# Expert outputs of a top-2 mixture: scatter with addition into running totals in place of storing both rows and combining them at the end

## What was changed

The gate weights are computed per routing group while routing goes on, and stored as two more columns of `row4` (258 values a row instead of 256): the first choice's weight, and the difference of the second's to it. Each gathered chunk so brings its weights; VectorE computes a `share` per row and multiplies the expert output by it after the bias. The residual `xres` is stored to `total_rows` ahead of the loop, and each chunk is scattered there with addition. A scatter is issued only after the one before has landed, since a node's two rows may lie in neighbouring chunks. Padding rows go to 128 extra rows. At the end three DMAs copy `total_rows` to `out`. The read-back, the combination on VectorE and the 50 output stores are gone.

```diff
-        row4 = dram("row4", [NODES, DIM])
-        done = dram("done", [2 * NODES + MAX_CHUNKS * 128, DIM])
+        row4 = dram("row4", [NODES, DIM + 2])
+        total_rows = dram("total_rows", [NODES + 128, DIM])
...
-                for t in range(TILES):
-                    e.wait_ge(s_out, t + 1)
-                    dst = rows_of(t, out, 1)
-                    for a, b in zip(SPLIT, SPLIT[1:]):
-                        e.dma_start(dst[a:b, :], xres[a:b, t, :]).then_inc(s_out_st, 16)
-                e.wait_ge(s_out_st, 32 * TILES)
+                e.wait_ge(s_out_st, 48)
...
+                e.wait_ge(s_pairs, 16 * len(SIZES))
+                e.wait_ge(s_total, 16 * (TILES + 1))
 
                 def scatter(k):
                     e.wait_ge(s_ytaken, k + 2)
-                    e.indirect_dma_start(done, bass.IndirectOffsetOnAxis(ap=to_i[:, k:k + 1].bitcast(U32), axis=0),
-                                         ybuf[:, k % 4, :], None).then_inc(s_y_st[k % 4], 16)
+                    if k:
+                        e.wait_ge(s_y_st[(k - 1) % 4], 16 * ((k - 1) // 4 + 1))
+                    e.indirect_dma_start(total_rows, bass.IndirectOffsetOnAxis(ap=to_i[:, k:k + 1].bitcast(U32), axis=0),
+                                         ybuf[:, k % 4, :], None, compute_op=ALU.add).then_inc(s_y_st[k % 4], 16)
...
                     if k:
                         e.wait_ge(s_xgtp, k)
+                        e.wait_ge(s_share, k)
...
-                        e.dma_start(row4[t * ROWS:(t + 1) * ROWS, :], xns[u][:, :]).then_inc(s_row4, 16)
+                        e.dma_start(row4[t * ROWS:(t + 1) * ROWS, 0:DIM], xns[u][:, :]).then_inc(s_row4, 16)
+                        e.dma_start(total_rows[t * ROWS:(t + 1) * ROWS, :], xres[:, t, :]).then_inc(s_total, 16)
+
+                def exponents(i):
+                    e.wait_ge(s_gap, i + 1)
+                    gap = gaps[:, routed[i][0]:routed[i][-1] + 1]
+                    e.activation(gap, gap, ACT.Exp).then_inc(s_gexp, 1)
+
+                def store_weights(i):
+                    e.wait_ge(s_weighed, i + 1)
+                    a, b = routed[i][0], routed[i][-1] + 1
+                    e.dma_start(row4.rearrange("(t p) d -> p t d", p=ROWS)[:, a:b, DIM:DIM + 2], pairs[:, a:b, :]).then_inc(s_pairs, 16)
...
                 settle(e)
-                pairs = done[0:2 * NODES, :].rearrange("(t p w) d -> p t (w d)", p=ROWS, w=2)
-                for i in range(GROUPS):
-                    for a, b in zip(SPLIT, SPLIT[1:]):
-                        e.dma_start(token_rows[a:b, i * UNROLL:(i + 1) * UNROLL, :], pairs[a:b, i * UNROLL:(i + 1) * UNROLL, :])\
-                            .then_inc(s_back[i], 16)
+                half = 16 * 97
+                for a, b in ((0, half), (half, 2 * half)):
+                    e.dma_start(out[a:b, :].rearrange("(q r) d -> q (r d)", q=16), total_rows[a:b, :].rearrange("(q r) d -> q (r d)", q=16))\
+                        .then_inc(s_out_st, 16)
+                e.dma_start(out[2 * half:NODES, :], total_rows[2 * half:NODES, :]).then_inc(s_out_st, 16)
...
+                def weigh(i):
+
+                    a, b = routed[i][0], routed[i][-1] + 1
+                    e.wait_ge(s_gexp, i + 1)
+                    ch(e.tensor_scalar(den[:, a:b], gaps[:, a:b], 1.0, None, ALU.add))
+                    ch(e.reciprocal(pairs[:, a:b, 0], den[:, a:b]))
+                    ch(e.scalar_tensor_tensor(pairs[:, a:b, 1], gaps[:, a:b], -1.0, pairs[:, a:b, 0], ALU.add, ALU.mult))
+                    e.sem_inc(s_weighed, 1)
...
                 choose(last)
-                e.sem_inc(s_gap, 1)
+                weigh(before)
+                weigh(last)
                 read_ranks(last)
                 mark_places(last)
...
+                def share(k):
+                    e.wait_ge(s_xg_in, e.snap(16 * k + 16))
+                    e.scalar_tensor_tensor(shares[:, ds(k, 1)], xg[:, DIM + 1:DIM + 2], odd[:, ds(k, 1)], xg[:, DIM:DIM + 1],
+                                           ALU.mult, ALU.add).then_inc(s_share, 1)
+
+                share(0)
...
+                        share(nc.s_assert_within(e.snap(k + 1), 0, MAX_CHUNKS + 1, skip_runtime_bounds_check_because="the number of chunks is at most MAX_CHUNKS"))
                         e.wait_ge(s_down, k + 1)
                         e.wait_ge(s_y_free, k + 1)
-                        e.tensor_tensor(ybuf[:, ds(k % 4, 1), :].rearrange("p a d -> p (a d)"), bank[3][:, 0:DIM],
-                                        b2bc[:, x * DIM:(x + 1) * DIM], ALU.add).then_inc(s_ytaken, 1)
+                        y = ybuf[:, ds(k % 4, 1), :].rearrange("p a d -> p (a d)")
+                        e.tensor_tensor(y, bank[3][:, 0:DIM], b2bc[:, x * DIM:(x + 1) * DIM], ALU.add).then_inc(s_yadd, 1)
+                        e.wait_ge(s_yadd, k + 1)
+                        e.wait_ge(s_share, k + 1)
+                        e.tensor_scalar(y, y, shares[:, ds(k, 1)], None, ALU.mult).then_inc(s_ytaken, 1)
...
-                for t in range(TILES):
-                    e.wait_ge(s_back[t // UNROLL], 32)
-                    x = xres[:, t, :]
-                    ch(e.scalar_tensor_tensor(x, token_rows[:, t, 0:DIM], c1[:, t:t + 1], x, ALU.mult, ALU.add))
-                    e.scalar_tensor_tensor(x, token_rows[:, t, DIM:2 * DIM], c2[:, t:t + 1], x, ALU.mult, ALU.add)\
-                        .then_inc(s_out, 1)
```

More of the change, by code:

```diff
@@ L160, in build_program @@
         ybuf = side_all[:, 2048:3072].rearrange("p (b d) -> p b d", b=4)
-        xg = side_all[:, 3072:3328]
+        xg = side_all[:, 4096:4096 + DIM + 2]
         xgT = side_all[:, 3328:3584].rearrange("p (k n) -> p k n", k=KB)
@@ L1147, in _ @@
                 e.iota(token_no[:, :], [[2 * ROWS, TILES], [1, 2]], base=1, channel_multiplier=2, **kw).then_inc(s_const, 1)
-                e.iota(pad_no[:, :], [[128, MAX_CHUNKS + 2]], base=2 * NODES + 1, channel_multiplier=1, **kw).then_inc(s_const, 1)
+                e.iota(pad_no[:, :], [[0, MAX_CHUNKS + 2]], base=NODES, channel_multiplier=1, **kw).then_inc(s_const, 1)
                 e.wait_ge(s_idx_in, 16)
@@ L1412, in build_program @@
         s_y_free = sem("expert_rows_landed")
-        s_back = [sem(f"token_rows_in{i}") for i in range(TILES // UNROLL)]
+        s_weighed = sem("gate_weights_ready")
+        s_pairs = sem("gate_weights_stored")
+        s_total = sem("totals_begun")
+        s_share = sem("shares_ready")
+        s_yadd = sem("bias_added")
         s_out = sem("out_ready")
@@ L1457, in build_program @@
         to_i = aux[:, 896:896 + MAX_CHUNKS + 2].bitcast(I32)
-        c1, c2, den = (rk[:, j, :] for j in range(3))
+        den = rk[:, 2, :]
         UPB = ((1, 0), (1, per_chunk), (2, 0), (4, 0))
-        token_rows = whole[0:ROWS, 0:TILES * 2 * DIM].rearrange("p (t d) -> p t d", t=TILES)
+        odd_i = aux[:, 960:960 + MAX_CHUNKS + 2].bitcast(I32)
+        odd = aux[:, 1024:1024 + MAX_CHUNKS + 2]
+        row_f = aux[:, 1088:1088 + MAX_CHUNKS + 2]
+        shares = aux[:, 1152:1152 + MAX_CHUNKS + 2]
+        pairs = aux[0:ROWS, 560:560 + 2 * TILES].rearrange("p (t w) -> p t w", w=2)
         def tile_cols(t):
@@ L1555, in _ @@
                         copy_normalised(turn_at[t])
+                    if t - 1 in turn_at:
+                        exponents(turn_at[t - 1])
+                    if t - 3 in turn_at:
+                        store_weights(turn_at[t - 3])
+                e.wait_ge(s_b2_in, 16)
+                e.dma_start(total_rows[NODES:NODES + 128, :], b2bc[:, 0:DIM]).then_inc(s_total, 16)
                 turn_agg(TILES - 1)
                 copy_normalised(len(SIZES) - 1)
-                e.wait_ge(s_gap, 1)
-                e.activation(gaps, gaps, ACT.Exp).then_inc(s_gexp, 1)
+                for i in range(len(SIZES)):
+                    if i in ENDING:
+                        exponents(i)
+                for i in range(len(SIZES)):
+                    if i not in [turn_at[t - 3] for t in range(TILES) if t - 3 in turn_at]:
+                        store_weights(i)
                 e.wait_ge(s_chunks, 1)
@@ L1814, in choose @@
                     e.sem_inc(s_route, 1)
+                    e.sem_inc(s_gap, 1)
+                def weigh(i):
[5 more added lines that the diff above has]
+                    e.sem_inc(s_weighed, 1)
                 def read_ranks(i):
@@ L1868, in _ @@
                     if t - 1 in rank_at:
+                        weigh(rank_at[t - 1])
                         read_ranks(rank_at[t - 1])
@@ L1915, in _ @@
                 taken = lists[:, 0:MAX_CHUNKS + 2]
-                ch.add(e.tensor_scalar(from_i, taken, -1.0, 0.0, ALU.add, ALU.max))
-                ch(e.tensor_scalar(pads, taken, 0.0, None, ALU.is_equal))
-                ch.add(e.tensor_scalar(from_i.bitcast(U32), from_i.bitcast(U32), 1, None, ALU.logical_shift_right))
-                ch(e.tensor_tensor(pads, pads, pad_no[:, :], ALU.mult))
[L1920 to L1926, removed]
```

(26 more changed lines are left out.)

## The program it belongs to

```python
gate_logits = x_flat @ Wg + bg + bias
topk_vals, topk_idx = jax.lax.top_k(gate_logits, TOP_K)      # TOP_K = 2
topk_w = jax.nn.softmax(topk_vals, axis=-1)
combine = (jax.nn.one_hot(topk_idx, NUM_EXPERTS, dtype=x.dtype) * topk_w[..., None]).sum(axis=1)
h = jax.nn.relu(jnp.einsum('td,edh->teh', x_flat, W1) + b1)
y = jnp.einsum('teh,ehd->ted', h, W2) + b2
out = jnp.einsum('ted,te->td', y, combine)
...
x = x + _L1_ffn_ref(_layernorm(x, axis=-1)[None], ...)[0]
```

## Baseline

| | us |
|---|---|
| median of three runs (lowest to highest) | 2340.61 (2339.86 to 2342.18) |
| the profiled execution's own time | 2340.59 |
| its span | 2338.5 |

### Profiler output for the unedited kernel

One profiled execution on the slowest core, in us unless ns is written; L12 is line 12 of the kernel. 1 busy time (PEld: TensorE's weight loads), 2 busy tenths in 40 slices (PEclk: granted clock), 3 DMA queues, 4 the chain that ended last, 5 costly groups with the idle time before them and its releaser, 6 DMA issues. The chain is left out here.

```text
span 2338.5 us, 36481 instructions
## 1 busy us (share of the span) xinstructions
PE 1936.6 (83%) x9089; PEld 1448.7 (62%) x9090; DVE 1095.3 (47%) x3172; ACT 359.3 (15%) x875; POOL 1364.9 (58%) x1417
## 2 busy tenths in 40 slices
PE   2899869989998975888889897598898888769991
PEld 0444446667666654777777676465555776568981
DVE  5422245445444432554566567465553554431214
ACT  0211111111111100111111113111110000013330
POOL 0000077777777737777777772677777777425541
PEclk7899979999999997999999998799998898879996
DMA  9747444445444434333333333533333333412226
GB/s 221 201 138 235 144 125 142 148 154 154 136 151 143 139 116 134 102 102 100 104 102 102 101 102 107 188 104 101 104 104 98 119 104 110 140 33 67 70 67 189
DMA packets 124599, 292.39 MB, mean 125 GB/s; under 512 B 27938, under 2 KB 66140, under 8 KB 117585
## 3 DMA queue, kind: packets, MB, share of 16 engines
q0 software_dynamic: 65376, 178.61, 26.2%
q1 hardware_dynamic: 43770, 70.03, 10.4%
q10 hardware_dynamic: 15328, 42.27, 5.8%
HBM read 218.25 MB, written 72.55 MB: 124 GB/s over the span
## 5 line engine op out<-in xcount | busy, mean ns | idle before, releaser
L338 POOL DMA_INDIRECT whole<-rel_table,row_idx x832 | 825.5, 992 | 301.4 <-issue 246.8
L412 PE MATMUL bank<-whole 128*125 x2700 | 670.1, 407 | 153.7 <-SPq L346 132.4
L412 PEld LDWEIGHTS bank<-whole 128*125 128x125 f32 x2700 | 527.7, 200 | 276.8 <-issue 185.4
L338 POOL DMA_INDIRECT whole<-row_table,row_idx x416 | 413.3, 993 | 190.0 <-issue 120.5
L364 DVE TENSOR_TENSOR whole<-iota_t,dst_of 128x750 f32<-128x750 f32 x225 | 200.1, 938 | 87.5 <-PE bank L412 58.2
L706 PE MATMUL bank<-whole,xts 128*125 128x512 f32 x400 | 178.1, 598 | 5.6 <-POOL xts L583 5.6
L973 PE MATMUL bank<-split 128*125 128x512 f32 (+1 forms) x750 | 169.9, 383 | 1.0 <-DVE split L1019 1.0
L973 PEld LDWEIGHTS bank<-split 128*125 128x125 f32 x750 | 132.7, 186 | 39.6 <-issue 11.6
L1516 POOL DMA_INDIRECT side<-row,aux x58 | 56.1, 967 | 153.4 <-PE bank L1718 94.6
L583 POOL COPY xts<-xnt 128x250 f32 x25 | 9.7, 395 | 231.5 <-PE bank L706 156.9
L706 PEld LDWEIGHTS bank<-whole,xts 128*125 128x125 f32 x400 | 75.6, 190 | 94.2 <-issue 87.3
(11 more groups left out here) (318 smaller groups left out, 2235.8 us busy)
## 6 DMA issues: line engine op xcount, KB each, us to landing
rel_table<-hst SPq DMA_DIRECT2D x25, 896.0 KB
rel_table<-hst ACTq DMA_DIRECT2D x25, 896.0 KB
whole<-in_L_gnn_bases SPq DMA_DIRECT2D x64, 240.0 KB, 8.6
whole<-rel_table,row_idx POOLq DMA_INDIRECT x832
whole<-in_L_ffn_W SPq DMA_DIRECT2D x16, 512.0 KB, 8.1
whole<-row_table,row_idx POOLq DMA_INDIRECT x416
whole<-done ACTq DMA_DIRECT2D x5, 1120.0 KB
rel_w<-whole SPq DMA_DIRECT2D x64, 64.0 KB, 2.5
```

The source lines that it names most:

```text
L338: e.indirect_dma_start(ring[:, c % SLOTS, 0:DIM], None, g.table, bass.IndirectOffsetOnAxis(ap=row_idx[:, c:c + 1].bitcast(U32), axis=0))\
L412: mm = e.matmul(ps[0:ROWS, 0:g.width], hots[h][:, j, :], ring[:, ds(slot, 1), 0:g.width].rearrange("p a d -> p (a d)"), start=False, stop= ...
```

## Expected

TensorE was taken to bound the steady expert loop at 3.73 us a chunk. The sum was 2340.6 - 19.3 (shorter tail) + 4.5 (new work) = 2326 us, with a range of 2314 to 2366.

## Timing with the edit

Change in run time: +2.3%.

The changed kernel took 2393.39 us (median of four runs, 2389.17 to 2397.83) against 2340.24 us of the kernel before (median of four): slower, with a ratio of 1.0226 and a 95% interval of 1.0204 to 1.0249. The profiled execution has a span of 2387.4 us, 48.9 us more than the 2338.5 us of before; it is the shortest of the four.

What follows compares the result with a forecast made beforehand.

Steps and rivals of the forecast that it cites:

- a tail 19 us shorter: Behind the expert loop: one copy and a last scatter replace read-back and stores, 19.3 us in place of 38.6.
- 4.5 us of new work: Ahead of and in the expert loop: about 1.5 us for exponents and weights, 3 us for multiply, share and late landings.
- 1 us for a last scatter: In the tail: 1 us more for the last adding scatter, beside 15.8 us of copy and about 2.5 us to land.
- The scatter chain: Expert loop: each adding scatter waits for the one before to land, estimated 3.4 us, just inside a chunk's 3.73 us.
- The strongest rival of the prediction: Expert loop: scatters land in 4.8 us, about 4.9 us a chunk, 49 us more, 2371 us; chance of slower 0.31.
- New work in the loop: Expert loop: the multiply, the share and late landings add 3 us.
- Ahead of the loop: Before the expert loop: VectorE waits for two exponents and their weights among the rankings, about 1.5 us more.

## Review

### Why the prediction was wrong

The forecast was a gain of 14 us, from a tail 19 us shorter less 4.5 us of new work. The tail gained 18.9 us; the rest cost 67.7 us. The main cause of the slower time is the chain of adding scatters: each must wait until the one before has landed, which makes a chunk 4.58 us where TensorE needs 3.73. The expert loop grew by 34.7 us. With the same scatters going to two tables in turn, so that none waits for its neighbour, the kernel took 2361.88 us and not 2393.39: the loop lost 21.4 us of its growth and the tail about 6. The second cause, 28.0 us, is that the stores which begin the totals were put on ScalarE's queue.

**The tail: right in size, and partly by luck.** It was put at 19.3 us after the change and measured 19.7, against 38.6 before. The parts were not as said, and two errors made up for each other. The copy of 3.2 MB was over within 12.8 us of its issue (issued at 2367.70, the last part at 2368.99 and landed 11.5 us later) and not 18.3, and then two scatters of padding rows, one waiting for the other, held the end for 7 us. The forecast had 1 us for a last scatter.

**The scatter chain: the step that failed.** The prediction saw the danger and put the landing of an adding scatter at 3.4 us, just inside a chunk's 3.73. That landing measured 3.8 us from the start of its issue, 1.4 us more than a plain one, of which 0.6 us are a longer issue on GpSimd (1.59 us against 0.99). And the estimate compared the landing alone with the chunk. A chain has a second term, from the landing to the start of the next issue, which the chain of waits shows as 0.73 us. The sum is 4.5 us, and most scatters are 4.58 us apart, 0.85 more than the 3.73 of a steady chunk. Over the 54 scatters of the loop the mean went from 3.94 us, since some chunks had waited before too, to 4.57, and 0.63 us in 53 steps are 33.5 of the 34.7 us. With a plain scatter behind the same wait (2.4 us to land) the loop was 239.2 us and not 261.5, and the kernel took 2355.64. The strongest rival of the prediction had this mechanism, with 4.9 us a chunk and 49 us more, where 4.58 and 34.7 were measured; its period came near by luck, since it had 4.8 us for the landing, 1 us too many, and only 0.1 us from there to the next issue. Its 2371 us left out the 4.5 us of other new work, and with the stores ahead of the loop the total was still worse.

The Trainium skill, page "DMA: Bandwidth & Descriptors", section "Rules for kernel authors", says that an accumulating DMA reads its destination first and writes it later with nothing holding the bytes in between, and that one must wait for the earlier DMA's semaphore. By that rule the wait can't simply be dropped; no run here tried it. The run with two tables got rid of the wait by separating the destinations, as that rule would have it.

**New work in the loop: 3 us forecast, 12.5 us measured.** These 12.5 us were measured with two tables and the stores moved; in the changed kernel itself the chain covers them, since there the gather goes out 0.30 us behind a scatter that waited, and no run took the share alone away. The multiply on VectorE, which was in the sum, was free: with it in place and without the share the loop took 227.0 us, against 226.8 before the change. What cost was the share that GpSimd's gather now also waits for. In a steady chunk the gather's issue started 0.67 us after the transposes had read the buffer, and 0.27 us after them without the share. The gather had little time to give: before the change it was issued at 2202.49 us and took 2.7 us to land, by this estimate 0.4 us ahead of the next transposes at 2205.56, and behind the first chunk TensorE did wait for it seven times, 5.1 us in all. That was a warning to price anything put in front of it. The page "Perfetto Trace Analysis" of the Trainium skill, section "Identifying Dependency Chains", says that an instruction waiting on several engines may get further semaphore instructions put in front of it. The trace shows no price for that here: where the share had ended 0.46 us ahead of the transposes, the gather with both waits started 0.29 us after them. In most chunks, where the share came later than that, the gather started 0.75 us after the share, so it is the way from VectorE's share to GpSimd's issue that costs.

**Ahead of the loop: 1.5 us forecast, 28.1 us measured.** The prediction looked at VectorE, on whose chain the new exponents and weights were put, and they cost nothing that the profile shows: between the last tile's `hst` copy and the first chunk's gather are 37.8 us after the change and 37.7 before. This is the second step that failed: it did not price the 32 more stores that ScalarE issues. On an empty queue the issue of a store took ScalarE 0.26 us. Behind others it grew to 2.4 and 2.84 us, and to 7.34 us in one case. ScalarE's copies in program order behind it wait, TensorE waits for the copies, and the GpSimd gathers wait for TensorE: in the edge stage 26.8 us and not 15.3. The idle time of ScalarE, at a 15% busy share, didn't help, because the stores come in bursts of up to five tiles. With the 26 full-row stores moved to SyncE's queue the time was 2365.38 us; without the six small stores of weights alone it was 2383.72.

**The first 1472 us, where the programs are the same, took 4.9 us more.** The median issue of an edge gather was 953 ns after and 946 before. It was 953 or 954 in each of the six kernels with an adding scatter, and 946 in the one where only the addition was taken away. By an estimate from these numbers 7 ns on the 832 gathers of this stretch are 5.8 us. So the addition's presence in the program has a small price long before the first scatter; it rests on one trace of each kernel, and its cause stays open.

The stages add up: 4.9 + 14.2 + 13.9 + 34.7 - 18.9 = 48.8 us of the 48.9. With the chain broken and the stores moved, the kernel took 0.9995 of the time before (0.9981 to 1.0010), and without the share as well 0.9933. These two leave half of the additions out, and the second the weights too, so they say what the parts cost and not that such a kernel is to be had.

### What to carry to other kernels

When each transfer must wait for the last, compare the loop's period with the full cycle, issue and landing and the time from landing to the next issue; here 3.8 us and 0.73 against 3.73. A new input of the operation with the least slack costs in every round, by the way from its producer to the issue even if it is ready in time, and new stores cost the engine that issues them once they come in bursts: look at the longest issue in the queue, not at the typical one, and at what stands behind it in program order. A tail that is replaced by work in the loop is gained once, and the loop pays for it in every chunk.

### What the runs showed of the hardware

- An indirect scatter of 128 rows of 1 KB with addition landed 3.8 us after the start of its issue, and 2.4 us without; its issue held GpSimd for 1.59 us against 0.99. With two in flight it kept both numbers, and without the share the loop took 227.0 us, against 226.8 with plain scatters before the change.
- From the landing of a scatter to the start of the next one that waits for it passed 0.73 us on GpSimd, where two issues with nothing to wait for are 0.30 us apart.
- A gather on GpSimd that waits for TensorE's transposes and for VectorE's share started 0.29 us after the transposes where the share was 0.46 us ahead of them, and in most chunks 0.75 us after the share, also where the share ended last.
- A store of 125 rows of 1 KB took ScalarE 0.26 us to issue on an empty queue and up to 3.68 us in a burst; behind a store of 625 packets of 8 bytes, a store of 128 rows took 7.34 us, and 2.17 us without it.
- A copy of 3.2 MB within device memory, in three DMAs, landed 12.8 us after its first issue, 250 GB/s. An adding scatter issued beside it took 12.7 us to land.
